# Score maxima in unused contraction rows of the low-key product, with routing low parts on GpSimd

**Trace summary.** One profiled execution on the slowest core, in us unless ns is written; L12 is line 12 of the kernel. 1 busy time (PEld: TensorE's weight loads), 2 busy tenths in 40 slices (PEclk: granted clock), 3 DMA queues, 4 the chain that ended last, 5 costly groups with the idle time before them and its releaser, 6 DMA issues. The chain is left out here.

```text
span 634.4 us, 12314 instructions
## 1 busy us (share of the span) xinstructions
PE 500.2 (79%) x4044; PEld 380.5 (60%) x4059; DVE 441.2 (70%) x865; ACT 255.8 (40%) x491; POOL 274.5 (43%) x289
## 2 busy tenths in 40 slices
PE   0524466389999999999998577959579899999946
PEld 0424464256667666767665355747458688888835
DVE  7899967773859595866846266985548577677744
ACT  1312243216272644536263355627625344434431
POOL 2298975726354353425351222321025455555420
PEclk9855776888999999999999979969769899999988
DMA  7200002111120202021120062227542122222239
GB/s 156 76 1 1 0 0 80 29 39 42 27 68 1 68 0 66 0 66 34 33 66 1 1 194 82 66 67 252 166 154 74 55 72 77 80 74 74 58 111 329
DMA packets 29501, 45.02 MB, mean 71 GB/s; under 512 B 4960, under 2 KB 21088, under 8 KB 28960
## 3 DMA queue, kind: packets, MB, share of 16 engines
q1 hardware_dynamic: 23536, 28.00, 15.9%
q0 software_dynamic: 4464, 14.42, 6.8%
q10 hardware_dynamic: 1472, 2.23, 1.1%
HBM read 26.94 MB, written 9.31 MB: 57 GB/s over the span
## 5 line engine op out<-in xcount | busy, mean ns | idle before, releaser
L804 DVE TENSOR_REDUCE at_cm<-psum 128x2 f32<-128x512 f32 (+1 forms) x96 | 60.4, 684 | 48.6 <-remote 47.6
L693 POOL TENSOR_SCALAR_AFFINE_SELECT at_pt<-at_pt 128x512 f32<-128x512 f32 x64 | 43.1, 684 | 59.1 <-ACT at_pt L728 56.9
L728 ACT ACTIVATE at_pt<-psum 128x512 f32<-128x512 f32 x96 | 56.0, 602 | 20.1 <-PE psum L1015 17.3
L1826 POOL DMA_INDIRECT y_scratch<-ex_y,place_i x39 | 38.5, 988 | 51.1 <-DVE ex_y L1979 51.1
L1820 POOL DMA_INDIRECT spare<-x_scratch,fetch_i x37 | 35.9, 971 | 55.4 <-PE ex_ps L1842 45.7
L1869 PE MATMUL ex_ps<-w_all,ex_h_hi 128*128 x156 | 59.4, 414 | 0.4 <-issue 0.4
L472 PE MATMUL psum<-s_a_re,s_zc 128*32 128x64 f32 x512 | 25.4, 297 | 40.2 <-DVE s_a_re L337 29.2
L676 POOL TENSOR_TENSOR at_m<-at_qk,at_rope 128x256 f32<-128x256 f32 x32 | 33.3, 1060 | 54.5 <-DVE at_qk L812 54.5
L1852 PE MATMUL ex_ps<-w_all,ex_x_hi 128*128 x156 | 52.1, 417 | 3.8 <-issue 3.1
L1917 ACT CAST ex_h_hi<-ex_ps 128x512 fp32r<-128x512 f32 x39 | 22.9, 588 | 75.1 <-PE ex_ps L1859 75.1
L1964 DVE TENSOR_TENSOR ex_hb<-ex_ps,shared_place 128x512 f32<-128x512 f32 x39 | 27.0, 692 | 31.9 <-PE ex_ps L1859 16.2
(11 more groups left out here) (293 smaller groups left out, 1446.4 us busy)
## 6 DMA issues: line engine op xcount, KB each, us to landing
wst<-in_rw SPq DMA_DIRECT2D x16, 512.0 KB, 3.8
at_km<-at_ka SPq DMA_DIRECT2D x32, 128.0 KB, 2.6
at_qm<-at_qc SPq DMA_DIRECT2D x32, 128.0 KB, 2.5
x_scratch<-shared_place POOLq DMA_DIRECT2D x4, 512.0 KB, 3.6
shared_place<-in_b_all POOLq DMA_DIRECT2D x1, 2048.0 KB, 7.9
shared_place<-y_scratch SPq DMA_DIRECT2D x8, 256.0 KB, 8.1
out<-h_all SPq DMA_DIRECT2D x8, 256.0 KB, 3.9
s_c_re<-in_x_t SPq DMA_DIRECT2D x2, 512.0 KB, 7.3
```

The costliest lines, as they stand in the source:

```text
L693: g.affine_select(out=d, in_=d, compare_op=ALU.is_ge, fill=0.0, base=0, pattern=[[0, 4], [1, P]], channel_multiplier=-1).then_inc(msk_g, 1)
L728: act.activation(pt[n % 2][:, c * 512:(c + 1) * 512], ps[:, SCORE + u % 4, :], ACT.Exp, scale=1.0 / math.sqrt(HS)).then_inc(ex_a, 1)
L804: v.tensor_reduce(dst, ps[:, SCORE + u % 4].rearrange("p (h k) -> p h k", h=4 if c == 0 else 2), AX_X, ALU.max).then_inc(mx_v, 1)
L1826: g.indirect_dma_start(out=y_dram, out_offset=bass.IndirectOffsetOnAxis(ap=place_i[:, i:i + 1], axis=0), in_=yo[i % 2][:], in_offset=None) ...
```

**Timings so far.**

| what | value |
|---|---|
| median of three runs | 634.27 us (631.2 to 635.22) |
| profiled execution, its own time | 636.12 us |
| span of the profiled execution | 634.4 us, mean granted clock 0.90 |
| busy in the span: PE, DVE, ACT, POOL | 500.2 (79%), 441.2 (70%), 255.8 (40%), 274.5 (43%) us |
| one batch step of attention, 217.20 to 245.20: PE, DVE, ACT, POOL busy | 27.21, 20.44, 13.43, 11.75 us of 28.00, clock 1.00 |
| 395 to 420 (routing, jobs 3 to 7): PE, DVE, ACT, POOL busy | 17.12, 23.93, 12.63, 9.59 us of 25.00, clock 0.93 |
| 440 to 460 (routing, jobs 12 to 15): PE, DVE, ACT, POOL busy | 12.74, 11.21, 13.14, 0.00 us of 20.00, clock 0.83 |
| ScalarE's L1323 (matrices' high parts) waited for loads, 360 to 475 | 12.0 us in 6 waits |

**Task.**

```python
def _L0_attn_ref(x, W_attn, b_attn, W_o, b_o):      # x: 8 x 256 x 256
    ...
    q, k = _apply_rope(q, k, sin, cos)
    scores = jnp.einsum('bhqd,bhkd->bhqk', q, k) / jnp.sqrt(jnp.float32(HS))   # HS = 16
    causal = jnp.tril(jnp.ones((Tx, Tx), dtype=bool))
    scores = jnp.where(causal, scores, -jnp.inf)
    w = jax.nn.softmax(scores, axis=-1)
    y = jnp.einsum('bhqk,bhkd->bhqd', w, v)
    ...

def _L0_ffn_ref(hidden, router_w, router_b, sw1, sb1, sw2, sb2, rw1, rb1, rw2, rb2):
    ...
    router_probs = jax.nn.softmax(flat @ router_w + router_b, axis=-1)
    topk_probs, topk_idx = jax.lax.top_k(router_probs, TOP_K)                  # 2 of 8
    ...
    sh = jax.nn.gelu(flat @ sw1 + sb1, approximate=False)                      # 256 -> 512
    shared_out = (sh @ sw2 + sb2) / N_SHARED                                   # 512 -> 256
    ...
    return (shared_out + mixed).reshape(b, s, d)
```

**Change tried.** In attention, rows 16 and 17 of each head in `kb` become ones instead of zeros. A second copy of the queries, `q2`, holds the high query parts in a head's first 16 rows, and the high and low parts of the negative maxima (now float32 halves of TensorE's reduced format) in rows 16 and 17. SyncE and ScalarE bring them there with eight small DMAs a batch, after `cz` is copied out of PSUM. The low-key product takes `q2` and adds the maxima itself, so the one-hot products are gone. In a step, the second half of the projections (`qkv(1)`) goes behind the output projection and the turning of the maxima on TensorE, and behind the add of the output projection on VectorE. In routing, GpSimd makes the activations' low parts of 10 jobs instead of 8 and the low parts of six of the matrices; the matrices are spread over other jobs; the inversion of the places moves from job 8 to job 10; and the low part of chunk 2's inputs is made ahead of the one-hot rows. The functions that pass `select` through are cut.

```diff
--- before.py
+++ after.py
@@ -500,7 +500,7 @@
         eng.wait_ge(semaphore, value)
 
 
-def attention_phase(nc, w_hi, w_lo, ps, b_qkv, b_o, rope, idn, ident_b, mask_b, select_b, h_all, stats2):
+def attention_phase(nc, w_hi, w_lo, ps, b_qkv, b_o, rope, idn, ident_b, mask_b, h_all, stats2):
 
 
 
@@ -513,7 +513,6 @@
 
         idb = sb("at_ident_b", [P, P], BF16)
         maskb = sb("at_mask_b", [P, 4 * P], BF16)
-        selb = sb("at_select_b", [P, NH, P], BF16)
         cs = sb("at_rope", [P, NT, 2, HS])
         bq = sb("at_b_qkv", [P, 3 * DM])
         bo = sb("at_b_o", [P, DM])
@@ -539,8 +538,9 @@
         qm = [sb(f"at_qm{i}", [P, NG, 4, SEQ], F32R) for i in range(2)]
         km = sb("at_km", [P, NG, 4, SEQ], F32R)
         cm = sb("at_cm", [P, NT, NH])
-        cb = sb("at_cb", [P, NT, 2, NH], BF16)
-        cz = sb("at_cz", [P, SEQ], BF16)
+        q2 = [sb(f"at_q2{i}", [P, NG, 4, SEQ], F32R) for i in range(2)]
+        cb = sb("at_cb", [P, NT, 2, NH])
+        cz = sb("at_cz", [2 * NH, SEQ], F32R)
         pt = [sb(f"at_pt{i}", [P, 3 * 512]) for i in range(2)]
         ot = sb("at_ot", [P, NG, SEQ])
         rc = sb("at_rc", [P, NT, NH])
@@ -574,6 +574,9 @@
         hd_q = sem("at_hd_q")
         hd_k = sem("at_hd_k")
         qm_in = sem("at_qm_in")
+        q2_in = sem("at_q2_in")
+        masks_2 = sem("at_masks_2")
+        max_in = sem("at_max_in")
         km_in = sem("at_km_in")
         mx_ps = sem("at_mx_ps")
         mx_v = sem("at_mx_v")
@@ -617,6 +620,12 @@
         def flat(t):
             return t.rearrange("p a b -> p (a b)")
 
+        def maximum_rows(eng, par, part):
+
+            for j in range(4):
+                eng.dma_start(q2[par][bass.ds(32 * j + HS + part, 1), :, j, :].bitcast(F32),
+                              cz[NH * part + j:NH * part + NH:4].bitcast(F32)).then_inc(max_in, 16)
+
         def stage_low(eng, f, t):
 
             eng.wait_ge(st_hi, 4 * f + 2 * t + 2)
@@ -628,12 +637,15 @@
         @block.sync
         def _(sp):
             for dst, src in ((bq[:], b_qkv.unsqueeze(0).to_broadcast([P, 3 * DM])), (cs[:], rope), (idb[:], ident_b),
-                             (maskb[:], mask_b), (selb[:], select_b), (bo[:], b_o.unsqueeze(0).to_broadcast([P, DM]))):
+                             (maskb[:], mask_b), (bo[:], b_o.unsqueeze(0).to_broadcast([P, DM]))):
                 sp.dma_start(dst, src).then_inc(const_in, 16)
             sp.wait_ge(prep, PREP)
             sp.wait_ge(masks, 1)
 
             def step(b, par, front, back, tail):
+                if back:
+                    sp.wait_ge(cz_a, b + 1)
+                    maximum_rows(sp, par, 0)
                 if not front:
                     return
                 f, new = b + 1, 1 - par
@@ -644,14 +656,19 @@
                     for j in range(4):
                         rows = slice(32 * j, 32 * j + 32)
                         sp.dma_start(out[rows, :, j, :].bitcast(F32), src[rows].bitcast(F32)).then_inc(landed, 16)
+                if isinstance(b, int):
+                    sp.wait_ge(masks_2, f + 1)
+                for j in range(4):
+                    rows = slice(32 * j, 32 * j + HS)
+                    sp.dma_start(q2[new][rows, :, j, :].bitcast(F32), qc[rows].bitcast(F32)).then_inc(q2_in, 16)
 
             steps(sp, step)
 
         @block.gpsimd
         def _(g):
             g.memset(mhalf[:], -0.5).then_inc(prep, 1)
-            g.memset(cz[:], 0.0).then_inc(prep, 1)
-            g.memset(st_kb[:, :, :, 1, :], 0.0).then_inc(prep, 1)
+            g.memset(st_kb[:, :, :, 1, 0:2], 1.0).then_inc(prep, 1)
+            g.memset(st_kb[:, :, :, 1, 2:], 0.0).then_inc(prep, 1)
             for t in vx:
                 g.memset(t[:, :, :, HS:32], 1.0).then_inc(prep, 1)
 
@@ -660,7 +677,7 @@
             g.tensor_tensor(rstd[:, 0:NT], vare[:, 0:NT], mhalf[:, 0:NT], ALU.pow).then_inc(rstd_done, 1)
             g.wait_ge(xn_done, NT)
             g.memset(km[:].bitcast(F32), 0.0).then_inc(masks, 1)
-            g.wait_ge(const_in, 16 * 6)
+            g.wait_ge(const_in, 16 * 5)
 
             def step(b, par, front, back, tail):
                 f = b + 1
@@ -681,6 +698,7 @@
                         g.tensor_tensor(rstd[:, NT:], vare[:, NT:], mhalf[:, NT:], ALU.pow).then_inc(rstd_done, 1)
                     if isinstance(b, int):
                         g.memset(qm[1 - par][:].bitcast(F32), 0.0).then_inc(masks, 1)
+                        g.memset(q2[1 - par][:].bitcast(F32), 0.0).then_inc(masks_2, 1)
                     g.wait_ge(xn_done, NT * f + NT)
                     tok = h_all[:, bass.ds(NT * f, NT), :]
                     g.tensor_tensor(tok, tok, bo[:].unsqueeze(1).to_broadcast([P, NT, DM]), ALU.add).then_inc(hb_g, 1)
@@ -743,7 +761,9 @@
                     stage(0)
                 if back:
                     act.wait_ge(cz_ps, b + 1)
-                    act.copy(cz[0:32, :], ps[0:32, PV_BANK, 0:P].bitcast(BF16)).then_inc(cz_a, 1)
+                    act.copy(cz[:], ps[0:2 * NH, PV_BANK, 0:SEQ]).then_inc(cz_a, 1)
+                    act.wait_ge(cz_a, b + 1)
+                    maximum_rows(act, par, 1)
                     exponentials(0)
                 if front:
                     copy_k(0)
@@ -807,7 +827,7 @@
                 def qkv_out(t):
 
                     if isinstance(b, int):
-                        v.wait_ge(const_in, 16 * 6)
+                        v.wait_ge(const_in, 16 * 5)
                     v.wait_ge(qk_ps, NT * f + t + 1)
                     v.tensor_tensor(qk[:, t].rearrange("p h d -> p (h d)"), ps[:, WORK + (2 if t else 1), :],
                                     bq[:, 0:2 * DM], ALU.add).then_inc(qk_v, 1)
@@ -874,23 +894,23 @@
                     maxima(3)
 
                     v.wait_ge(mx_v, UNITS * b + UNITS)
-                    v.tensor_scalar(cb[:, :, 0, :], cm[:], -1.0, None, ALU.mult).then_inc(cb_v, 1)
+                    v.tensor_scalar(cb[:, :, 0, :].bitcast(F32R), cm[:], -1.0, None, ALU.mult).then_inc(cb_v, 1)
                     v.wait_ge(cb_v, 2 * b + 1)
-                    v.scalar_tensor_tensor(out=cb[:, :, 1, :], in0=cm[:], scalar=-1.0, in1=cb[:, :, 0, :],
+                    v.scalar_tensor_tensor(out=cb[:, :, 1, :].bitcast(F32R), in0=cm[:], scalar=-1.0, in1=cb[:, :, 0, :],
                                            op0=ALU.mult, op1=ALU.subtract).then_inc(cb_v, 1)
-                if front:
-                    qkv_out(1)
-                if isinstance(b, int) and b < 0:
-
-                    v.wait_ge(h_a, 3)
-                    v.wait_ge(h_v, 3)
-                    variances(range(NT, TILES), range(VAR_FIRST, TILES))
                 if tail:
                     v.wait_ge(o_ps, z + 1)
                     v.wait_ge(hb_g, z + 1)
                     tok = h_all[:, bass.ds(NT * z, NT), :]
                     v.tensor_tensor(tok, ps[:, WORK + 1, :].rearrange("p (t d) -> p t d", t=NT), tok,
                                     ALU.add).then_inc(o_v, 1)
+                if front:
+                    qkv_out(1)
+                if isinstance(b, int) and b < 0:
+
+                    v.wait_ge(h_a, 3)
+                    v.wait_ge(h_v, 3)
+                    variances(range(NT, TILES), range(VAR_FIRST, TILES))
                 if front:
                     rotate(1)
                     copy_q(0)
@@ -939,7 +959,7 @@
                     if isinstance(b, int) and b < 0:
                         pe.wait_ge(h_a, 1)
                     if isinstance(b, int):
-                        pe.wait_ge(const_in, 16 * 6)
+                        pe.wait_ge(const_in, 16 * 5)
                     pe.wait_ge(xhi_s, f + 1)
                     pe.wait_ge(xlo_s, f + 1)
                     if t == 0:
@@ -1006,14 +1026,9 @@
                         out = ps[:, SCORE + u % 4, :]
                         keys = slice(0, P) if c < 2 else slice(P, SEQ)
                         x = qm[par][:, n, 2 * c:2 * c + 2, :] if c < 2 else qm[par][:, n, :, P:SEQ]
-                        heads_ = (2 * c, 2 * c + 1) if c < 2 else range(4)
-                        width = SEQ if c < 2 else P
-                        for i, j in enumerate(heads_):
-                            pe.matmul(out[:, i * width:(i + 1) * width], selb[:, 4 * n + j, :],
-                                      cz[:, SEQ - width:SEQ], start=i == 0, stop=False, skip_group_check=True)
-                        pe.matmul(out, ka[par][:, n, keys], x, start=False, stop=False, skip_group_check=True)
-                        pe.matmul(out, kb[par][:, n, keys], x, start=False, stop=True,
-                                  skip_group_check=True).then_inc(sc_ps, 1)
+                        y = q2[par][:, n, 2 * c:2 * c + 2, :] if c < 2 else q2[par][:, n, :, P:SEQ]
+                        pe.matmul(out, ka[par][:, n, keys], x, start=True, stop=False)
+                        pe.matmul(out, kb[par][:, n, keys], y, start=False, stop=True).then_inc(sc_ps, 1)
 
                 def weigh(s, vals, n):
 
```

(58 more changed lines are left out.)

**Effect.** Change in run time: +4.3%.

The kernel became slower: 662.07 us median (661.87 to 663.37) against 634.75 us (631.2 to 638.65) of the kernel before beside it, a ratio of 1.0434 with a 95% interval of 1.0395 to 1.0473. The prediction was 626 us, between 613 and 636.

A forecast was written before the change was run, and what follows sets the result against it. The prediction took attention as bound by TensorE (busy 27.21 of 28.00 us a step) and routing before job 8 by VectorE. It summed 634.3 + 5 (attention) - 13 (routing) = 626 us, 8 times in 10 between 613 and 636.

The forecast's parts named there:

- The transfer's length: Attention, maxima to TensorE by DMA: a group of four takes 2.54 us, so scores begin some 2.5 us later than before.
- half a microsecond: Attention before the change: the first score product began about half a microsecond after the 0.36 us copy of `cz`.
- The cover: Attention: `qkv(1)`, about 2.2 us long, placed in the gap before the scores; VectorE's chain to the maxima unchanged.
- The one-hot products: Attention on TensorE: they cost about 0.23 us a score bank, 2.8 us a batch of 12 banks, 22 us in all.
- the limit behind the scores: Attention: behind the scores ScalarE has about 12 us of exponentials and copies against 11 us left on TensorE.
- The sum for attention: A step 0.5 us longer, 4 us for attention, with 1 us for clearing `q2`: 5 us added.
- Clearing the second query copy: Attention: clearing `q2` adds 1 us.
- The first term: Routing: low parts and one-hot rows no longer precede chunk 2's input on VectorE; job 8 starts near 413.5, gaining 8 us.
- The second term: Routing: matrices load earlier, where ScalarE waited 12.0 us for them; 6 us gained.
- The strongest case against itself: ScalarE and the maxima's DMA lengthen eight steps by 1.5 us each, routing gains only 5: 641 us; slower by over 1%: 0.09.

**Why the prediction was wrong.**

**The main cause.** The negative maxima used to reach TensorE through one 0.36 us copy and one-hot products. Now they go through eight small DMAs a batch, and TensorE stands still until they land. Leaving that transfer out brought the changed kernel from 662.07 to 639.07 us; it costs 22 of the 27.5 us by the ratios (1.0434 and 1.0088). In the profiled executions 6.8 us of it lie in the last batch's step and what follows it (36.6 us with the transfer, 29.8 without), where no projections are left to cover it and TensorE waited 4.80 us for it. Putting the second half of the projections, which had been moved to cover the transfer, back in its old place as well brought it to 625.72 us (ratio 0.9882), another 13 us. Against these 35 us stands a gain of 7.5 us, routing's part included. (The 13 us are measured with the transfer gone; the transfer with the projections in their old place was not run, so how the 35 us divide between the two in that order stays open.) The slowdown is attention's alone: with only the attention part changed the kernel took 666.09 us, with only the routing part 633.24 us.

**The transfer's length: the step that failed first.** In the trace of the kernel before, a row for the four DMAs of the masked keys gives 2.54 us. The prediction took this for the time of the group from start to landing, and so expected the scores 2.5 us later than before. But that row is only the time in which the queue issues them, about 0.6 to 0.7 us each. In the changed kernel SyncE's queue issued for 2.92 us, and TensorE went on 1.4 us after that: 4.3 us from the end of the maxima's copy to the scores. Before, it was 0.15 us. (The prediction's half a microsecond there is counted from the copy's start.) So, counted from the copy, the scores came 4.2 us later than before, and the 2.2 us of projections moved into the gap left a wait of 2.65 us instead of some 0.3. With four DMAs a batch instead of eight (only the high parts moved) issuing took 1.50 us, the last part again 1.5 us, and the kernel 650.98 us. The profile of the kernel before would have told it: one of its DMAs from SBUF to SBUF takes 2.5 to 2.6 us from its own issue to landing, and the fourth of a group is issued some 2 us after the first, about 4.5 us in all. The Trainium skill, "DMA: Bandwidth & Descriptors", section "Anatomy of one DMA — SWDGE (gpsimd) path", puts a fixed part of about 2 us on each DMA, whatever its size, most of it for confirming the last write (measured there on GpSimd's path). The trace agrees in kind, for DMAs issued by SyncE: those of 64 and 128 KB in this stage landed 2.5 and 2.6 us after their issue (medians), and with the last one of 4 KB TensorE went on 2.1 us after its issue began (243.30 to 245.39).

**The cover: a term that was missing.** The prediction counted the 2.2 us of the half projections as cover for the transfer and nothing for taking them away from where they stood. There they had covered VectorE's work on the low part of y and on the last maxima. Without them TensorE waited 1.25 us and 0.49 us in each step. Before, a steady step had neither wait. With the transfer left out a step took 29.3 us in the new order and 27.25 in the old one.

**The one-hot products: right price, wrong worth.** The prediction read that they cost 0.23 us a score bank, 2.8 us a step. A bank fell from 0.71 to 0.46 us, so the price was right. But with transfer and new order both taken away a step fell only by 1.4 us, from 28.65 to 27.25. The masked keys' DMAs (0.78 us), the masking on GpSimd (0.49 us) and the output's add (0.47 us) became the waits that end last.

**ScalarE: named as the limit behind the scores, and it wasn't the last to end.** The prediction had its 12 us of exponentials and copies lengthen the step. In a steady step ScalarE's work behind the scores took 11.0 us, almost without a gap (214.98 to 225.97), and ended 0.4 us before TensorE began its next step (226.38). Its long wait was ahead of that work: 5.2 us a step until the transfer had landed and the first scores were made, and 46.3 us in all ahead of the exponentials, against 20.1 before. What may be ScalarE's is the wait for the masked keys (0.85 us a step), whose DMAs start only when ScalarE, between its exponentials, has copied the keys (221.67). No run moved that copy.

**The sum for attention.** Predicted were 0.5 us a step and 5 us in all; measured were 2.6 us in four of the steady steps and 4.2 in two, 7.8 us in the step of batch 0, 4.4 us in the last step and behind it, and 31.1 us in all. Clearing the second query copy, which was put at 1 us, stood 3.51 us ahead of the masking in the step of batch 0. With it moved ahead of the steps that step fell from 39.08 to 33.84 us; the kernel took 659.47 us, too close to 662.07 to be told from it by the times alone. In two steady steps the granted clock fell to 0.62 after the 2.65 us wait. With eleven products in the wait it stayed at 1.00 and these 1.6 us each were gone; the kernel took 658.6 us, which again overlaps the full change. Other steps had the same wait and no fall, so the clock is a by-product and not the cause.

**Routing: predicted 13 us, measured 1.7.** The prediction added 8 us for an earlier start of job 8 (the ninth of the shared MLP's 16 jobs, for which TensorE had waited 7.64 us) and 6 us for earlier loads of the expert matrices, less 1. The first term failed, in two ways. First, job 8 started 2.9 us later behind job 0, not 8 us earlier (39.8 against 36.9 us). Six matrices' low parts on GpSimd, 2.4 us each, held up VectorE's short instructions: one of 0.18 us took 2.27 us and ended together with GpSimd's. The Trainium skill, "SBUF — State Buffer", section "Who interferes with whom", says that GpSimd and VectorE share a pair of ports, and that for some kinds of VectorE instruction the later of the two is blocked until the other has ended. The trace agrees: GpSimd's began first (434.98, VectorE's 435.20), and the ends coincide at 437.4. Second, an early job 8 wasn't worth its own time. With the new order but all matrices on VectorE, job 8 started 30.3 us behind job 0, and the kernel took 634.34 us, the same as before (ratio 0.9995), because ScalarE waited for matrices to be loaded (19.1 us in all, 12.0 before) and TensorE for ScalarE. So the gain at job 8 is real there and worth nothing at the end. The second term came out near its size: in the changed kernel the jobs from job 8 on took 38.5 us instead of 43.2. With the 2.9 us lost at job 8 that leaves the 1.8 us by which the stage is shorter. That the loads are what sets the end of routing is read from the timelines (ScalarE waited 7.4 us for them instead of 12.0). No run isolated it, and the granted clock over these jobs was higher too (0.91 against 0.86).

**The strongest case against itself** that the prediction gave had the transfer and ScalarE lengthen each step by 1.5 us, and routing gain only 5 us: 641 us. It had the transfer right as the thing to fear, at 1.5 us a step where a steady step showed 2.6 (4.2 with the fall of the clock), and routing's gain still three times too large.

**What to carry to other kernels.**

Several small DMAs from one queue are issued one after another: read a group's time in a timeline as issue only, and add the landing of the last. Price a transfer on the path between two engines' work as (number - 1) times the issue plus one full landing (here 3 x 0.73 + 2.1 = 4.3 us), and remember the steps of the pipeline in which there is nothing to cover it. Before work is moved to cover a wait, ask which wait it was covering where it stood. A stall taken away in the middle of a stage is worth only what its end gains, so follow the chain to the stage's last instruction before adding it to a sum.

**What was not expected of the hardware.**

- A DMA of 4 KB from SBUF to SBUF cost 0.6 to 0.7 us of issue on its queue, and four of them 2.5 to 2.9 us in a steady step; behind the last issue it took 1.4 to 1.5 us until TensorE went on, with two on the queue or with four.
- After the same idle time of 2.65 us the granted clock fell in some steps (0.62 over 4.3 us) and stayed at 1.00 in others; a fall cost 1.6 us. With products in place of the idle time it stayed at 1.00.
- While GpSimd made subtractions of 128x1024 (2.4 us each) and 128x512 (1.3 us each), VectorE instructions over 39 or 40 elements lasted 1.1 to 2.3 us instead of 0.2.
